# Attention: score and value tiles of 384 and 256 columns as three products of high and low parts

### Which function is being tuned?

```python
q = (x @ wq).reshape(B, S, HQ, D).transpose(0, 2, 1, 3)
k = (x @ wk).reshape(B, S, HKV, D).transpose(0, 2, 1, 3)
v = (x @ wv).reshape(B, S, HKV, D).transpose(0, 2, 1, 3)
...
q = q * cos + rotate_half(q) * sin
k = k * cos + rotate_half(k) * sin
k = jnp.repeat(k, HQ // HKV, axis=1)
v = jnp.repeat(v, HQ // HKV, axis=1)
scores = jnp.einsum('bhqd,bhkd->bhqk', q, k) / jnp.sqrt(jnp.float32(D))
scores = jnp.where(causal, scores, jnp.float32(-1000000000.0))
attn = jax.nn.softmax(scores, axis=-1)
o = jnp.einsum('bhqk,bhkd->bhqd', attn, v).transpose(0, 2, 1, 3).reshape(B, S, HQ * D)
x = resid + o @ wo
```

### What was edited?

The score tiles of 384 and 256 columns, and the value pieces of the same widths, are made as three products of high and low parts. Only tiles of 128 columns stay f32. For this GpSimd splits 384 columns of each q instead of 128; VectorE subtracts three pieces of the transposed probabilities per head instead of one, and three of four v tiles per sequence instead of one; ScalarE copies the second bank of transposes in two pieces (128 and 384 columns). To find room the parts of the probabilities and kT lose a buffer (probabilities: one set of parts instead of two; kT: two heads instead of four), so the steps that make k and its parts are moved to later heads. The order of the value pieces becomes 0, 1, 3, 2.

```diff
--- before.py
+++ after.py
@@ -1028,11 +1028,14 @@
         qT = place("qT", [P, 2, SEQ], 63264)
         raw_wq = place("raw_wq", [P, NK, QH * D], 67392)
         pr = place("pr", [P, 2, PAIRS * P], 67392)
-        pt = place("pt", [P, 2, (PAIRS - NT) * P], 77632)
+        pt3 = place("pt3", [P, P], 77632)
+        pt2_lo = place("pt2_lo", [P, 2 * P], 78144, F32R)
+        v_lo_12 = place("v_lo_12", [P, 2, KVH * D], 79680, F32R)
         raw_wk = place("raw_wk", [P, NK, KVH * D], 83776)
-        v0_hl = place("v0_hl", [P, 2, KVH * D], 83776, F32R)
+        v_hi_all = place("v_hi_all", [P, NT - 1, KVH * D], 83776, F32R)
+        v_lo_0 = place("v_lo_0", [P, KVH * D], 89920, F32R)
         raw_wv = place("raw_wv", [P, NK, KVH * D], 87872)
-        v = place("v", [P, NT - 1, KVH * D], 87872)
+        v3 = place("v3", [P, KVH * D], 91968)
         cos_sb = place("cos_sb", [P, SEQ], 94016)
         sin_sb = place("sin_sb", [P, SEQ], 96064)
         small = iter(range(98112, 99840, 32))
@@ -1056,17 +1059,21 @@
         ln1_sb = little("ln1_sb", [P, NK])
         eps_ln, eps_rms = little("eps_ln", [P, 1]), little("eps_rms", [P, 1])
         wv_hl = place("wv_hl", [P, 2, NK, KVH * D], 99840, F32R)
-        q_hl = place("q_hl", [P, 2, 2, P], 109824, F32R)
+        q_hl = place("q_hl", [P, 2, 2, 3 * P], 177920, F32R)
         xT = place("xT", [P, 2, NK, SEQ], 111872, F32R)
         rc = place("rc", [P, 2, SEQ], 120064)
         rs = place("rs", [P, 2, SEQ], 124160)
         wq_hl = place("wq_hl", [P, 2, NK, QH * D], 128768, F32R)
         wo_hi = place("wo_hi", [P, QH, HID], 161536, F32R)
-        kT = place("kT", [P, KVH, SEQ], 177920)
-        k_hl = place("k_hl", [P, 2, 2, SEQ], 186112, F32R)
+        k_hl = place("k_hl", [P, 2, 2, SEQ], 184064, F32R)
+        kT = place("kT_even", [P, SEQ], 192256), place("kT_odd", [P, SEQ], 109824)
         wo_lo = place("wo_lo", [P, QH, HID], 194304, F32R)
         oT = place("oT", [P, 2, 2, SEQ], 210688, F32R)
-        pt0_hl = place("pt0_hl", [P, 2, 2, SEQ], 221152, F32R)
+        pt_his = place("pt_his", [P, 9 * P], 221152, F32R)
+        pt0_lo = place("pt0_lo", [P, SEQ], 225760, F32R)
+        pt1_lo = place("pt1_lo", [P, 3 * P], 227808, F32R)
+        pt_hl = ((pt_his[:, 0:4 * P], pt0_lo[:]), (pt_his[:, 4 * P:7 * P], pt1_lo[:]), (pt_his[:, 7 * P:9 * P], pt2_lo[:]))
+        v_hl = [(v_hi_all[:, j, :], v_lo_12[:, j - 1, :] if j else v_lo_0[:]) for j in range(NT - 1)]
         wo_hl = (wo_hi, wo_lo)
         self.xr = xr
 
@@ -1551,14 +1558,14 @@
                 steps += {2: [("ra", 2 * r + 1)], 3: [("rb", 2 * r)], 4: [("rx", NK * r + k) for k in range(NK)], 5: [("rl", r)],
                           6: [("rm", r)], 7: [("ru", r)], 8: [("rp", r)], 9: [("rq", r)], 10: [("rs", 2 * r + 1), ("sc", sc)],
                           11: [("rz", r), ("sc", sc + 1)], 12: [("ry", r), ("sc", sc + 2)], 13: [("sc", sc + 3)]}.get(h, [])
-            if b < BATCH and h == 2:
+            if b < BATCH and h == 4:
                 steps.append(("k", kv + 2))
-            if b < BATCH and h == 4:
+            if b < BATCH and h == 8:
                 steps.append(("k", kv + 3))
             if b < BATCH and h == 1:
                 steps.append(("kx", kv + 1))
-            if b < BATCH and h in (GRP - 1, 2 * GRP - 1):
-                steps.append(("kx", kv + (h + 1) // GRP + 1))
+            if b < BATCH and h in (5, 9):
+                steps.append(("kx", kv + h // GRP + 1))
             if 0 <= n - 1 < ALL_Q:
                 steps.append(("o", n - 1))
             if n < ALL_Q:
@@ -1592,11 +1599,11 @@
             elif what == "x":
                 jobs += [("x", n, (lo_ok, 1))]
             elif what == "v":
-                jobs += [("v", n, (act_free, 1) if n % NT else (v_lo, 1))]
+                jobs += [("v", n, (act_free, 1) if n % NT == NT - 1 else (v_lo, 1))]
             elif what == "s":
                 jobs += [("s", (n, g), (e_ok, m)) for g, m in ((3, 1), (2, 2), (1, 1))]
             elif what == "p":
-                jobs += [("p", (n, 0), (pt_lo, 1)), ("p", (n, 1), (pt_a, 1)), ("p", (n, 2), (pt_a, 1))]
+                jobs += [("p", (n, g), (pt_lo, 1)) for g in range(3)]
             elif what == "o":
                 jobs += [("o", n, (o_lo, 1))]
             elif what == "rx":
@@ -1704,12 +1711,13 @@
                         if i:
                             fill(te, "s", (n, i))
                         out = score_place(n, i)
-                        if i == NT - 1:
-                            te.wait_ge(k_lo, kv + 1)
-                            product(out, lambda a: q_hl[:, n % 2, a, :], lambda a: k_hl[:, kv % 2, a, :], True, False)
+                        if i:
+                            if i == NT - 1:
+                                te.wait_ge(k_lo, kv + 1)
+                            product(out, lambda a: q_hl[:, n % 2, a, (i - 1) * P:i * P],
+                                    lambda a: k_hl[:, kv % 2, a, 0:(i + 1) * P], True, False)
                         else:
-                            te.matmul(out, qT[:, n % 2, i * P:(i + 1) * P], kT[:, kv % KVH, 0:(i + 1) * P],
-                                      start=True, stop=False)
+                            te.matmul(out, qT[:, n % 2, 0:P], kT[kv % 2][:, 0:P], start=True, stop=False)
                         m = te.matmul(out[:, i * P:(i + 1) * P], identb[:], future[:], start=False, stop=True)
                         if i != 2:
                             m.then_inc(pe, 1)
@@ -1726,16 +1734,15 @@
                 elif what == "o":
                     b, g = n // QH, n % QH // GRP
                     fill(te, "o", n)
-                    te.wait_ge(act_free, (NT - 1) * (b + 1))
-                    te.wait_ge(v_lo, b + 1)
-                    te.wait_ge(pt_lo, n + 1)
-                    product(where("o", n)[:], lambda a: v0_hl[:, a, g * D:(g + 1) * D],
-                            lambda a: pt0_hl[:, n % 2, a, :], True, False)
-                    te.wait_ge(pt_a, 2 * (n + 1))
-                    for j in range(1, NT):
-                        m = te.matmul(where("o", n)[:, j * P:SEQ], v[:, j - 1, g * D:(g + 1) * D],
-                                      pt[:, n % 2, T_AT[j]:T_AT[j] + (NT - j) * P],
-                                      start=False, stop=j == NT - 1)
+                    te.wait_ge(act_free, b + 1)
+                    te.wait_ge(v_lo, (NT - 1) * (b + 1))
+                    for j in (0, 1, 3, 2):
+                        if j < NT - 1:
+                            te.wait_ge(pt_lo, 3 * n + j + 1)
+                            m = product(where("o", n)[:, j * P:SEQ], lambda a: v_hl[j][a][:, g * D:(g + 1) * D],
+                                        lambda a: pt_hl[j][a], j == 0, j == 2)
+                        else:
+                            te.matmul(where("o", n)[:, j * P:SEQ], v3[:, g * D:(g + 1) * D], pt3[:], start=False, stop=False)
                     m.then_inc(pe, 1)
                 elif what == "wo":
                     h = n % QH
@@ -1830,15 +1837,15 @@
                                    scale=ln1_sb[:, k:k + 1]).then_inc(hi_ok, 1)
                 elif what == "v":
                     full(act, "v", n)
-                    if n % NT:
-                        act.activation(v[:, n % NT - 1, :], where("v", n)[:], ACT.Copy).then_inc(act_free, 1)
+                    if n % NT == NT - 1:
+                        act.activation(v3[:], where("v", n)[:], ACT.Copy).then_inc(act_free, 1)
                     else:
-                        act.activation(v0_hl[:, 0, :], where("v", n)[:], ACT.Copy).then_inc(v_hi, 1)
+                        act.activation(v_hl[n % NT][0], where("v", n)[:], ACT.Copy).then_inc(v_hi, 1)
                 elif what == "kx":
                     act.wait_ge(qk_ok, heads_at["k", n] + 1)
                     if n >= 2:
                         full(act, "s", (GRP * (n - 1) - 1, 3))
-                    act.activation(k_hl[:, n % 2, 0, :], kT[:, n % KVH, :], ACT.Copy).then_inc(k_hi, 1)
+                    act.activation(k_hl[:, n % 2, 0, :], kT[n % 2][:], ACT.Copy).then_inc(k_hi, 1)
                 elif what == "s":
                     for m, i in enumerate(TILES):
 
@@ -1858,17 +1865,16 @@
                         act.activation(a, a, ACT.Copy, scale=rrec[:, n % 2, i:i + 1]).then_inc(p_ok, 1)
                 elif what == "p":
                     full(act, "p", (n, 0))
-                    if n >= 2:
-                        full(act, "o", n - 2)
+                    if n:
+                        full(act, "o", n - 1)
                     else:
                         act.wait_ge(wo_lo_ok, 1)
-                    act.activation(pt0_hl[:, n % 2, 0, :], where("p", (n, 0))[:], ACT.Copy).then_inc(pt_hi, 1)
+                    act.activation(pt_hl[0][0], where("p", (n, 0))[:], ACT.Copy).then_inc(pt_hi, 1)
                     full(act, "p", (n, 1))
-                    act.activation(pt[:, n % 2, T_AT[1]:T_AT[1] + 4 * P], where("p", (n, 1))[:],
```

(33 more changed lines are left out.)

### What does the profiler show before the change?

One profiled execution on the slowest core, in us unless ns is written; L12 is line 12 of the kernel. 1 busy time (PEld: TensorE's weight loads), 2 busy tenths in 40 slices (PEclk: granted clock), 3 DMA queues, 4 the chain that ended last, 5 costly groups with the idle time before them and its releaser, 6 DMA issues.

```text
span 1155.8 us, 21678 instructions
## 1 busy us (share of the span) xinstructions
PE 1072.5 (93%) x7153; PEld 824.0 (71%) x7153; DVE 829.8 (72%) x1987; ACT 681.9 (59%) x1740; POOL 417.7 (36%) x470
## 2 busy tenths in 40 slices
PE   6798999987979999999999999999999886999993
PEld 3556657473758887788878888778888745888772
DVE  4796997978867776787866878768787462344786
ACT  4554556463557775677665766657667623555554
POOL 9511305050252222232553223622227043555552
PEclk9899999998989999999999999999999987999997
DMA  4000000070099000000010000100002924556664
GB/s 140 1 1 1 1 2 1 2 256 2 27 207 209 16 7 1 1 1 1 31 44 1 1 1 20 55 1 1 1 1 70 397 112 147 193 166 223 228 223 155
DMA packets 50507, 85.31 MB, mean 74 GB/s; under 512 B 5344, under 2 KB 41440, under 8 KB 49632
## 3 DMA queue, kind: packets, MB, share of 16 engines
q1 hardware_dynamic: 42720, 62.91, 18.7%
q0 software_dynamic: 7680, 21.01, 5.1%
HBM read 46.07 MB, written 37.83 MB: 73 GB/s over the span
## 4 chain that ended last, share of the span: by engine, by line
PE 81%; DVE 7%; issue 3%; DMA 3%; ACT 3%; POOL 2%; ACTq 0%; POOLq 0%; SPq 0%; DVEq 0%
PE bank L1661 9%; PE bank L1662 8%; PE bank L1663 8%; PE bank L1711 7%; PE bank L2182 7%; PE bank L1736 6%; PE bank L1723 5%; PE bank L417 4%; PE bank L2196 3%; PE bank L441 3%; PE bank L471 3%; PE bank L421 2%; PE bank L445 2%; PE bank L451 2%; PE bank L2172 2%
## 5 line engine op out<-in xcount | busy, mean ns | idle before, releaser
L1851 ACT ACTIVATE pr<-bank,nmax 128x512 f32<-128x512 f32 (+3 forms) x256 | 131.4, 525 | 128.1 <-DVE nmax L1963 127.9
L2055 POOL TENSOR_TENSOR qT<-rc,rs 128x512 f32<-128x512 f32 x64 | 82.3, 1287 | 278.1 <-DVE rs L1926 278.1
L1858 ACT ACTIVATE pr<-pr,rrec 128x512 f32<-128x512 f32 (+3 forms) x256 | 123.0, 551 | 25.5 <-DVE rrec L1969 25.4
L2156 POOL DMA_INDIRECT ys<-yo,goal_u x96 | 93.1, 970 | 83.5 <-ACT yo L2219 50.0
L1963 DVE TENSOR_REDUCE nmax<-bank 128x1 f32<-128x512 f32 (+3 forms) x256 | 108.6, 484 | 11.4 <-PE bank L1713 9.8
L1711 PE MATMUL bank<-kT,qT 128*128 128x384 f32 (+2 forms) x384 | 112.4, 410 | 4.6 <-DVE oT L1980 3.0
L2182 PE MATMUL bank<-w_all,e_xT 128*128 x384 | 104.8, 396 | 1.3 <-ACT e_xT L2207 0.5
L1736 PE MATMUL bank<-pt,v 128*128 128x384 f32 (+2 forms) x384 | 93.6, 379 | 0.0
L1736 PEld LDWEIGHTS bank<-pt,v 128*128 128x128 f32 x384 | 72.7, 189 | 26.5
L1980 DVE TENSOR_TENSOR oT<-bank,oT 128x512 fp32r<-128x512 f32 x64 | 44.2, 690 | 61.4 <-ACT oT L1878 61.2
L1723 PE MATMUL bank<-ident,pr 128*128 128x128 f32 x640 | 82.1, 273 | 5.8 <-ACT pr L1851 3.5
(11 more groups left out here) (389 smaller groups left out, 2850.1 us busy)
## 6 DMA issues: line engine op xcount, KB each, us to landing
xs<-zeros SPq DMA_DIRECT2D x2, 6168.0 KB, 49.8
w_all<-in_we SPq DMA_DIRECT2D x4, 3072.0 KB, 14.2
xin<-xs SPq DMA_DIRECT2D x23, 514.0 KB, 4.1
yg<-ys SPq DMA_DIRECT2D x16, 512.0 KB, 7.9
raw_wq<-in_wq SPq DMA_DIRECT2D x1, 2048.0 KB, 8.6
x<-x1d SPq DMA_DIRECT2D x4, 512.0 KB, 6.9
x1d<-x SPq DMA_DIRECT2D x1, 1536.0 KB, 8.5
ys<-yo,goal_u POOLq DMA_INDIRECT x96, 3.9
```

The source lines that it names most:

```text
L1851: act.activation(pr[:, n % 2, P_AT[i]:P_AT[i] + (i + 1) * P], score_place(n, i), ACT.Exp, bias=nmax[:, n % 2, i:i + 1], accum_out=rsum[:, ...
L1858: act.activation(a, a, ACT.Copy, scale=rrec[:, n % 2, i:i + 1]).then_inc(p_ok, 1)
L2055: i = pool.tensor_tensor(dst, rc[:, m % 2, :], rs[:, m % 2, :], ALU.add)
L2156: pool.indirect_dma_start(out=ys[:, :], out_offset=bass.IndirectOffsetOnAxis(ap=goal_u[:, i // LOADS % 4, i % LOADS:i % LOADS + 1], axis=0 ...
```

### How long did it take before?

| | before |
|---|---|
| median of 3 runs | 1157.73 us (1157.25 to 1159.36) |
| profiled execution | 1157.58 us |
| its span | 1155.8 us, 21678 instructions |
| PE (TensorE matmul) | 1072.5 us, 93% of the span |
| DVE (VectorE) | 829.8 us, 72% |
| ACT (ScalarE) | 681.9 us, 59% |
| POOL (GpSimd) | 417.7 us, 36% |
| PE's share of the chain that ended last | 81% |

### What was predicted before the run?

It took TensorE to set the attention stage's pace. From 1157.7 us it subtracted 29 us of TensorE saving and added 11 us lost to VectorE falling behind: about 1140 us, range 1126 to 1153.

### Faster or slower?

Slower: a run takes 2.0% more time than it did.

| | before | after |
|---|---|---|
| median of 4 runs (lowest to highest) | 1157.49 us (1156.14 to 1159.36) | 1179.99 us (1177.23 to 1180.55) |
| ratio | | 1.0195 (95% interval 1.0171 to 1.0218) |
| profiled execution, its span | 1157.58, 1155.8 us | 1180.24, 1178.1 us |
| PE busy | 93% | 90% |
| DVE busy | 72% | 76% |

What follows compares the result with a forecast made beforehand.

Steps and rivals of the forecast that it cites:

- TensorE's saving: Attention matmuls on TensorE: split values save 0.20 us a head and split scores 0.25, together 0.45 us.
- the 0.96 it charged: VectorE in attention: two more subtractions a head, 384 and 256 columns, cost 0.55 and 0.42 us, about 0.96 us.
- 91% of the new time: VectorE in the attention stage: with the added subtractions, busy about 130 of some 143 us.
- a third of the gain: Heads that also rotate a k or do routing work: VectorE falls behind and TensorE waits, losing 11 us.
- on the path: Attention stage: TensorE's 0.45 us a head over 64 heads, 29 us, all shortens the kernel's time.
- The rival it named: VectorE's ordered queue paces most heads, outweighing TensorE's saving by 0.2 us a head: about 1170 us; slower had chance 0.10.
- together with ScalarE: Attention stage: VectorE's ordered queue, together with ScalarE's exponentials and copies, comes close to TensorE's pace.

### Why was the prediction wrong?

**The main cause.** The change makes the kernel 22.5 us slower because two more subtractions a head, for which VectorE needs 0.79 us, lie on a round trip between VectorE and ScalarE that was already within 0.24 us of TensorE's pace. The old kernel with only two VectorE operations of these widths added, and every matmul as it was, took 1176.32 us against 1157.16. The changed kernel with the two subtractions cut to 16 columns took 1147.67 us. So those two operations alone move the time by +19 us on the old kernel, and cutting them short takes 32 us off the new one.

**The round trip.** VectorE works through one ordered list per head: the reciprocal, then other work of the head, the rotation of a q, the reductions of the scores, the oT subtraction, and the subtractions of the transposed probabilities. In the middle ScalarE must make the exponentials of the scores just reduced before it copies oT, and VectorE waits for that copy. In a plain head (one without the rotation of a k and without routing work) of the changed kernel the parts are 0.09 (reciprocal) + 1.26 (a normalisation) + 2.16 (rotation) + 3.39 (reductions and the wait for ScalarE) + 0.61 (oT) + 1.39 (three subtractions) = 8.90 us, which is the measured period. With 0.60 us for one subtraction the same sum gives 8.11 us. The old kernel repeated after 8.35 us there, with TensorE busy in all of it, since TensorE was the slower. The slack was 0.24 us, and 0.79 - 0.24 = 0.55 us is the growth from 8.35 to 8.90. The runs bear the sum out: with the two subtractions cut to 16 columns the period fell by 0.60 us for 0.60 us less of VectorE's work, and the old kernel with the two operations added took 8.90 us a head as well.

**What the prediction had right.** It put TensorE's saving at 0.45 us a head from the spacing of matmuls in the chain of waits. The new passes came out as it took them: 0.17 us at 384 columns, 0.12 at 256. With the score tiles alone split, a plain head went from 8.35 to 8.11 us and the kernel took 1148.32 us, faster by 9 us. It took the two added subtractions from listed lengths, 0.55 and 0.42 us, and those came out too; as they follow each other on VectorE they take 0.79 us, less than the 0.96 it charged. The Trainium skill's "FP8 and Floating Point Precision", section "TensorE Precision Notes", says that true FP32 makes four passes through the array. This trace agrees: 1.7 ns a column for f32 is 3.8 times the 0.45 ns (0.23 us over 512 columns) of one split pass.

**The step that failed.** The prediction found VectorE at 91% of the new time on average and charged 11 us, in its words a third of the gain of 29 us (by its own numbers 38%), for heads with extra work. That treated VectorE's idle time as room. It was not: 1.71 us of it a head are spent waiting for ScalarE inside the round trip, and in a plain head this number is 1.71 before and after and in the runs with the two operations added or cut. The idle time that is room is the one that ends with TensorE: 0.15 us are listed in this head before, none after. So the gain of 29 us was not reduced by a third. It was lost whole, with 22.5 us more, since the value side's saving on TensorE is worth nothing once TensorE is not the slower. Splitting the values with their subtractions took 1176.87 us, and the two VectorE operations without the split 1176.32 us.

**A second step that failed.** The prediction took all of TensorE's 0.45 us a head as "on the path". In a plain head the old round trip of 8.11 us allows no more than 0.24 us of it, even if the subtractions cost nothing; by the prediction's saving TensorE alone would need 7.90 us (an estimate, 8.35 - 0.45). The changed kernel with the two subtractions cut to 16 columns has the whole of TensorE's saving and 0.19 us a head left of the two subtractions. Its plain head took 8.30 us, and it gained 9.5 us against the old one and not 29. Splitting the scores alone gained 8.8 us.

**The rival it named.** It said that the slower ending would come if VectorE's ordered queue set the pace in most heads, at about 1170 us, and gave it one chance in ten. In kind that is what happened, 10 us further out. The words "together with ScalarE" stood in the prediction, but the round trip was never added up from the timeline.

**Why the parts do not add up.** Scores alone gave -9 us and values alone +20, in sum +11, while the whole gave +22.5. The scores save time on TensorE only, which counts only while TensorE is the slower. Next to the longer round trip nothing of it is left in a plain head: 8.90 us with split scores and without.

**VectorE's busy share.** The Trainium skill's "Perfetto Trace Analysis", section "Identifying the Most-Contended Engine", says that occupancy is a fair measure of how close VectorE is to its roofline. In a plain head of the changed kernel, whose period VectorE and ScalarE set alone, VectorE was busy 7.10 of 8.90 us, 80%. As a measure of VectorE alone that stands, with a fifth of the time left. It is not the room in which work can be added for nothing: of that there was none in this head.

**What stays open.** The per-head sum explains the plain heads. From one reciprocal to the next, all heads together, the attention stage grew by 23.1 us, 0.37 a head, against 0.55 in a plain one; heads with routing work or work on k grew by more or by less, and were not added up one by one. The whole change took 3 us more than the values alone (1179.99 and 1176.87 us); the intervals of their ratios overlap. If the difference is real, the steps of k, which the whole change moves to later heads, may have a part in it. In each of the second to fourth sequences the stretch from the tenth head's reciprocal to the eleventh's now holds the subtraction that makes the low part of a k (0.61 us). It took 10.5 us, and 9.5 with the values alone, and in the second sequence a neighbouring VectorE operation of the routing took 1.07 us there in place of 0.44. About 1.1 us more went where TensorE's granted clock was 0.50 to 0.53, from 657 to 660 us, and the run with the values alone had 1.00 there. GpSimd's longer splits may have a part too. None of these was run by itself.

### What carries over to other kernels?

When work moves from the busiest engine to one with idle time, ask what ends that idle time. Where it ended with the engine being relieved it was room here, and where it ended with a third engine that in turn waited for this one it was part of a closed round trip: once that round trip was the slower, 0.60 us less work took 0.60 us off the period. Take one repeating iteration, add up the round trip by start-to-start distances, and compare it with the bound engine's period. The difference is the room for added work, here 0.24 us a head and not the 2 us of idle time, and it is also the most that the relief of the bound engine can bring.

### What did the runs show of the hardware?

In these traces VectorE's operations, like matmuls, follow each other closer than their listed lengths: the subtraction of 512 columns is listed at 0.68 us and takes 0.60 to the next, those of 384 and 256 are listed at 0.88 us together and take 0.79. One of 16 columns takes (0.79 - 0.61) / 2 = 0.09 us.

TensorE's granted clock fell in three stretches of the changed kernel between 400 and 850 us, each time after TensorE had waited: 3.40 us for an exponential before the first, 0.99 and 0.88 us before the second, 3.38 us before the third. Windows after, columns as above:

```profile
600.00:610.00 10.00, 8.70 (x52) 7.99 (x53) 5.73 (x13) 7.10 (x20) 4.23 (x5) 0.83 0.16 54
603.00:604.00 1.00, 1.00 (x7) 1.00 (x6) 0.87 (x2) 1.00 (x5) 0.96 (x1) 0.50 0.37 132
610.00:620.00 10.00, 9.30 (x57) 7.96 (x56) 8.07 (x16) 6.37 (x19) 2.30 (x2) 1.00 0.00 0
658.00:659.00 1.00, 1.00 (x7) 1.00 (x7) 0.16 (x1) 0.76 (x3) 0.00 (x0) 0.50 0.00 0
```

The 0.50 is the lower level, 1.2 GHz; the 1.00 is 2.4 GHz. The wait before the first, on TensorE, and a pass of 256 columns in the second, in the chain of waits (start us, us to the next piece):

```profile
601.30 0.44 PE L1731 MATMUL bank<-ident,pr 128*128 128x128 f32 x2 [3.40 <-ACT pr L1858]
```

```profile
657.88 0.21 PE bank L1669
```

In the first and the third (599.8 to 611.7 us and 754.2 to 769.9) VectorE and ScalarE hold the chain, so the lower clock did not set the time. In the second TensorE holds it, with twelve passes of 256 columns that take 0.21 us each in place of 0.12: about 1.1 us. So the lower clock came after the waits and had at most a small part in the 22.5 us. The plain heads ran at 1.00 before and after. The old kernel with the two VectorE operations added lost 19 us with lower clocks in two windows of 10 us only (0.93 and 0.90, from 600 to 620 us), which can have cost 1.7 us at most (an estimate, 0.7 + 1.0).
